# Another queue for two kinds of loads, and the residual transposes moved behind the feed-forward matmuls

### Which function is being tuned?

```python
ctx = jnp.einsum('bhcxy,bcyhd->bcxhd', probs, v3).reshape(b, s, e)
attn = ctx @ Wo.T + bo
...
x = _layernorm(x + attn)
xq, xs = _mx_quantize(x2)      # x2 = x as rows of 1024
wq, ws = _mx_quantize(w2)
xd = (xq * xs[..., None]).reshape(x2.shape)
wd = (wq * ws[..., None]).reshape(w2.shape)
x = _layernorm(x + (xd @ wd.T + bias))
```

### What does the change do?

The two `wf` loads and the `xres` loads (the residual rows) are issued on ScalarE's queue, no longer on SyncE's. `b_front(gi)` stands at the head of group gi, after `b_ffn(gi - 1)`; before, it stood in group gi - 1 between `b_oproj(gi + 1)` and `b_ffn(gi - 1)`. For group 0 its place is the same.

```diff
-    dma_load("sp", wf_hi[:], wf_scr_hi, [wf_scr_b], [wf_fm_b])
-    dma_load("sp", wf_lo[:], wf_scr_lo, [wf_scr_b], [wf_fm_b])
+    dma_load("act", wf_hi[:], wf_scr_hi, [wf_scr_b], [wf_fm_b])
+    dma_load("act", wf_lo[:], wf_scr_lo, [wf_scr_b], [wf_fm_b])
...
-            dma_load("sp", xres[:, goff + ti * D: goff + (ti + 1) * D],
+            dma_load("act", xres[:, goff + ti * D: goff + (ti + 1) * D],
                      xp[(t + 2) * 128:(t + 3) * 128, :], [], [xres_b[gs]])
...
     b_oproj(1)
-    b_front(0)
     for gi in range(NT // 2):
+        b_front(gi)
         sA = b_ln1_quant_steps(gi)
         sB = b_tail_steps(gi - 1) if gi > 0 else []
...
             b_oproj(gi + 2)
-        if gi + 1 < NT // 2:
-            b_front(gi + 1)
         b_ffn(gi)
```

### Where does the old version spend its time?

One profiled execution on the slowest core, in us unless ns is written; L12 is line 12 of the kernel. 1 busy time (PEld: TensorE's weight loads), 2 busy tenths in 40 slices (PEclk: granted clock), 3 DMA queues, 4 the chain that ended last, 5 costly groups with the idle time before them and its releaser, 6 DMA issues.

```text
span 2641.0 us, 36212 instructions; the slowest of 8 cores (2629.4 to 2641.0 us)
## 1 busy us (share of the span) xinstructions
PE 1838.5 (70%) x14760; PEld 1507.4 (57%) x14760; DVE 799.8 (30%) x1157; ACT 668.2 (25%) x1154; POOL 58.1 (2%) x92
## 2 busy tenths in 40 slices
PE   2212168978978878889789788788839667667444
PEld 2201157866756757667577577676628555556333
DVE  2466601021121021121211210211222445555443
ACT  1213311132232232232321322322312221222221
POOL 0001100000000000000000000000000000000000
PEclk9997579989988999999999999899859878878776
DMA  4102110000000000000000000000042011110000
GB/s 130 48 23 76 60 33 17 17 9 16 9 17 9 9 25 9 9 17 9 17 9 9 17 13 5 9 9 1 9 159 77 25 36 48 49 49 33 17 17 17
DMA packets 23710, 77.01 MB, mean 29 GB/s; under 512 B 3701, under 2 KB 4085, under 8 KB 23290
## 3 DMA queue, kind: packets, MB, share of 16 engines
q1 hardware_dynamic: 14842, 45.32, 5.4%
q0 software_dynamic: 7552, 25.17, 3.4%
q10 hardware_dynamic: 1152, 4.19, 0.5%
HBM read 53.71 MB, written 20.97 MB: 28 GB/s over the span
## 4 chain that ended last, share of the span: by engine, by line
PE 57%; DVE 21%; issue 9%; ACT 7%; DMA 5%; DVEq 1%; ACTq 0%; SPq 0%; POOL 0%; POOLq 0%
PE pb L257 42%; PE psE L258 5%; PE pb L262 4%; DVE probs L272 3%; PE psE L257 3%; ACT probs L267 3%; PE psO L258 2%; PE psO L257 2%; DVE x_hi L272 2%; DVE qscW1b L272 1%; ACT lnsc L267 1%; DVE ctxF L272 1%; DVE zb_sb L286 1%; DVE x_lo L272 1%; DVE xdf_lo L272 1%
## 5 line engine op out<-in xcount | busy, mean ns | idle before, releaser
L257 PE MATMUL pb<-probs,v_tm 128*65 128x128 f32 x2560 | 392.0, 302 | 193.3 <-DVE probs L272 193.3
L257 PEld LDWEIGHTS pb<-probs,v_tm 128*65 128x65 f32 x2560 | 310.2, 152 | 245.9 <-issue 229.1
L272 DVE TENSOR_TENSOR probs<-probs,m 128x512 f32<-128x512 f32 x128 | 88.2, 689 | 655.2 <-ACT probs L267 655.2
L267 ACT ACTIVATE probs<-psE,killb_sb 128x512 f32<-128x512 f32 x192 | 131.9, 687 | 284.1 <-PE psE L258 280.8
L257 PE MATMUL pb<-x_hi,wk_hi 128*128 128x256 bf16 x640 | 183.5, 287 | 24.5 <-DVE v_tm L692 22.8
L257 PE MATMUL pb<-x_lo,wk_hi 128*128 128x256 bf16 x640 | 183.1, 286 | 0.0
L257 PE MATMUL pb<-x_hi,wk_lo 128*128 128x256 bf16 x640 | 183.1, 286 | 0.0
L257 PE MATMUL pb<-x_hi,wv_hi 128*128 128x256 bf16 x640 | 174.4, 273 | 0.0
L257 PE MATMUL pb<-x_lo,wv_hi 128*128 128x256 bf16 x640 | 174.4, 273 | 0.0
L257 PE MATMUL pb<-x_hi,wv_lo 128*128 128x256 bf16 x640 | 174.4, 273 | 0.0
L286 DVE COPY v_tm<-pb 128x512 f32<-128x512 f32 x40 | 27.6, 691 | 464.2 <-PE pb L262 462.0
(11 more groups left out here) (173 smaller groups left out, 3371.7 us busy)
## 6 DMA issues: line engine op xcount, KB each, us to landing
x_tm<-xp SPq DMA_DIRECT2D x20, 512.0 KB, 3.6
xres<-xp SPq DMA_DIRECT2D x16, 512.0 KB, 4.2
out<-outs POOLq DMA_DIRECT2D x16, 512.0 KB, 3.0
wraw<-wq SPq DMA_DIRECT2D x8, 512.0 KB, 3.8
wraw<-wf SPq DMA_DIRECT2D x8, 512.0 KB, 3.9
ctx_scr_hi<-cxh POOLq DMA_DIRECT2D x16, 256.0 KB, 3.0
ctx_scr_lo<-cxl POOLq DMA_DIRECT2D x16, 256.0 KB, 3.0
xdt<-wo SPq DMA_DIRECT2D x8, 512.0 KB, 3.6
```

The costliest lines, as they stand in the source:

```text
L257: e.matmul(c, a, b, start=s1, stop=s2) if t is None else
L267: a=accum: e.activation(o, i, f, bias=b, scale=s, accum_out=a),
L272: e.tensor_tensor(o, a, b, op=k),
```

### How fast was the old version?

| what | value |
|---|---|
| time, 2 runs | 2644.45 and 2667.01 us, median 2655.73 us |
| profiled execution: its own time, its span | 2642.52 us, 2641.0 us |
| spans of the 8 cores | 2629.4 to 2641.0 us |
| PE, DVE, ACT busy, share of the span | 70%, 30%, 25% |
| chain that ended last | PE 57%, DVE 21%, issue 9%, ACT 7%, DMA 5% |
| 1980 to 2000 us, first output projection: PE busy, granted clock | 20.00 us, 0.88 |
| 1960 to 1980 us, just before it: PE busy, granted clock | 1.05 us, 0.50 |
| 2000 to 2600 us, the groups: PE busy per 100 us | 40.87 to 78.24 us |

### What was predicted before the run?

In the second half TensorE waits on chains and its peak is not the limit. 12 + 22 = 34 us off a time between 2644 and 2656 us gives about 2618 us, 2600 to 2640 in 8 of 10 cases.

### Faster or slower?

Change in run time: -0.55%.

The changed kernel takes 2631.06 us (median of 25 runs) against 2643.99 us (median of 24). The ratio of the times is 0.9945, with a 95% interval of 0.9933 to 0.9957: 14.5 us off 2644 us, between 11 and 18 us; the two medians lie 12.9 us apart. A few runs of either kernel were disturbed and stand far above these medians; the ratios leave them out. The profiled execution took 2630.99 us.

The account below looks back on a forecast made before the run.

Parts of the forecast that it names:

- 12 from the queues: Start of the second half: context loads no longer queue behind wf, so the first output projection starts about 12 us earlier.
- 22 from `b_front`: Later groups: moving b_front behind the feed-forward matmuls gains 3.2 us net, seven times, 22 us.
- The context loads begin about 9 us earlier, so the first output projection starts 12 us earlier.: Start of second half: context loads begin at 1952.41, end near 1966; output projection, before at 1978.95, starts about 12 us earlier.
- their slowing by `wf`: First four context loads: 2.5 to 3.3 us each, the last ones slowed by wf, ending near 1966.
- 5.8 us leave the end of quantization in every group.: Between quantization's end and the feed-forward transposes: b_front stands there from 2137.33 to 2143.17, 5.8 us on the chain.
- At its new place `b_front` delays the layernorm by 2.5 us.: Behind the feed-forward matmuls: b_front costs about 3.7 us, some 1.2 us hidden behind last evacuations; layernorm starts 2.5 us later.
- net of 3.2 us a group: Each later group: gain left after b_front's cost at its new place, 3.2 us, seven times.
- The 4.2 us wait of ScalarE for the first residual load of a pair is hidden.: xres loads on ScalarE: the 4.2 us wait falls while VectorE quantizes and should be hidden.
- The forecast's way to a slower time, about 2667 us: All seven groups: full 5.8 us of b_front plus ScalarE's 4.2 us wait, 29 us lost against 12 gained; slower: 0.03.

### Why was the prediction right in direction and more than twice too large?

The main cause of the gain is the new place of `b_front` (transposes back with the residual add). With `b_front` moved and every load left on its old queue, the kernel took 0.9970 of the time before (0.9945 to 0.9996; 0.9958, 11 us, by the medians of the same runs); with the queues changed and `b_front` left in place, 1.0013 (0.9988 to 1.0038). In the trace of the change, the stretch from the first output projection to the first feed-forward lost 5.3 us and the seven periods after it 6.1 us: 11.4 us on the slowest core (12.2 us on the mean of the eight), in the stretches where `b_front` stood or now stands. The wait for the first output projection lost 1.2 us more (mean of the cores). The sum, 12.6 to 13.5 us, is near the measured 14.5 us (11 to 18). The forecast was 34 us off, 12 from the queues and 22 from `b_front`. The measured 2631 us lies inside the forecast range of 2600 to 2640 us because the range was wide: nearly all of the 12 us was missing, and half of the 22.

**"The context loads begin about 9 us earlier, so the first output projection starts 12 us earlier."** They did begin earlier, and the projection did not: 1.2 us on the mean core. The step that failed is the length of the last two loads. The prediction named their slowing by `wf` and let four loads end in about 14 us; they took 4.7, 4.0, 8.9 and 8.9 us, because `wf_hi` started on the other queue 1.6 us before the third and `wf_lo` 0.5 us before the fourth. That `wf` is the reason was shown by taking it away: with `wf` issued behind the context loads the third and fourth took 4.5 us, and the kernel was 12.7 us faster than the changed one. It also takes the chain of loads: with a buffer for each load, so that all of a group were out before `wf`, `wf` kept its place on ScalarE's queue and the kernel was 16 us faster than the changed one. A second queue let the loads be issued sooner but moved no more bytes: from 1940 to 1995 us the slowest core loaded 10.46 MB at 190 GB/s before and 10.56 MB at 192 GB/s after. The Trainium skill, in "DMA: Bandwidth & Descriptors", section "Issuing engines are not separate DMA queues", says that loads issued by different engines run on the same 16 DMA engines and interleave. This case's trace agrees: 8.9 us for 256 KB beside `wf` on the other queue, 2.5 to 4.5 us without it.

**"5.8 us leave the end of quantization in every group."** It was 4.8 us. Of the 5.84 us that the forecast counted as `b_front`'s, the first 1.01 us is quantization's own last operation, which was still at work (it starts at 2212.37 and takes 1.23 us). It stands there whatever comes next: the changed kernel has the same 1.01 us before `xdf_lo`, the first evacuation for the feed-forward.

**"At its new place `b_front` delays the layernorm by 2.5 us."** The mechanism and nearly the size were right: 2.9 us. From the last feed-forward matmul to the layernorm's first read were 1.0 us before and 3.9 us after. The layernorm's statistics read both tiles of the group through one buffer and wait for the fourth add. (The forecast's net of 3.2 us a group should read 3.3, from 5.8 less 2.5.)

**Not in the sum: the first bank of each feed-forward (its first 48 matmuls) got slower.** On the slowest core it took 7.07 us on average before (eight groups) and 7.43 us after, 0.4 us more; on the mean of all eight cores 7.17 and 7.40 us, 0.2 us more. TensorE's granted clock was 0.50 in the 16 us before a feed-forward (the 1.2 GHz level), and the first bank runs while it rises; the second bank took 5.24 us in both kernels. TensorE was busy for 6.09 of the 19 us before a feed-forward in the old kernel and for 2.18 of 16 us in the new one; whether that is the reason was not tried. The three terms give 4.8 - 2.9 - 0.4 = 1.5 us a group (1.7 with the 0.2 us of all cores), 10.5 to 12 us for seven groups, against 3.2 us and 22 us forecast, and 11.4 to 12.2 us in the trace.

**"The 4.2 us wait of ScalarE for the first residual load of a pair is hidden."** Right. With these loads back on SyncE's queue the periods were 72.9 to 74.4 us, against 72.9 to 74.3 us with them on ScalarE's. The forecast's way to a slower time, about 2667 us, needed this wait on the chain and all 5.8 us of `b_front` behind the feed-forward, where it cost 2.9; it did not come about.

### What carries over to other kernels?

Before a load is moved to another queue so that it stops blocking others, ask what it will run beside: if the small loads are issued right behind it, they pay for its bytes. Issue what is needed first, and the large load that is needed 100 us later behind it; and look whether loads into one buffer wait for one another without need. When work is moved from one end of a serial chain to the other, only the difference of the two waits counts; take each from where the operation before really ends, and read that end from the engine's own instructions: a piece of a chain of waits can be that operation still at work.

### What did the runs show that was not expected?

- The first bank of the feed-forward alternates in the changed kernel, 8.14, 6.88, 7.90, 6.76, 7.84, 6.74, 7.83 us over the last seven groups, where on the slowest core it stayed between 6.84 and 7.05 us before (7.73 in the last group). On three of the other cores before, it began at 8.0 to 8.2 us and fell to 7.1 us. The alternation stands in the kernel with `wf` behind the context loads as well. Why the clock comes back later in every second group was not tried.
- The two halves of the change, each alone, give ratios of 0.9970 and 1.0013; their product, 0.998, lies above the 0.9945 of both together, and the intervals only just allow it. By the medians of the same runs the halves are 0.9958 and 1.0002, their product 0.9960, and both together 0.9952, which leaves 2 us. The traces do show something: with `b_front` moved and all loads on SyncE's queue, the seven periods take 516.2 us on the mean of the cores, 2.0 us more than in the changed kernel, on every core. Most of it stands in the last two periods, where the first bank of the seventh feed-forward takes 8.2 to 8.3 us and not 6.7. With the residual loads on ScalarE's queue and `wf` on SyncE's the periods take 514.4 us, as in the changed kernel, so it seems to go with the residual loads; by what way stays open.
